# Second expert stage: relu, square and mask of every chunk on VectorE instead of every other chunk

**Trace summary.** The page is one execution under the profiler, slowest core; times in us unless marked ns, Lnnn a source line. Parts: engine busy times, 40 slices in busy tenths (PEclk is TensorE's granted clock), DMA queues, the critical chain, the costliest instruction groups (busy, mean ns, idle before and its releaser), DMA issues.

```text
span 1857.8 us, 25249 instructions
## 1 busy us (share of the span) xinstructions
PE 1649.1 (89%) x7956; PEld 1254.2 (68%) x7956; DVE 1214.2 (65%) x2874; ACT 954.0 (51%) x1854; POOL 639.9 (34%) x706
## 2 busy tenths in 40 slices
PE   6989997699999999999999888989889888888899
PEld 6979987477776767676767655666556555555565
DVE  5552446686768686867677857765357677777865
ACT  3612414566565656565655646565535555553532
POOL 2940302355554545454545432321002222211100
PEclk9989977799999999999999989999899999999999
DMA  5002001495423333333334462231000111112232
GB/s 89 1 2 25 1 6 39 126 207 130 100 94 92 92 91 94 89 97 89 98 87 120 125 167 69 71 85 35 18 18 24 29 29 29 46 35 73 86 103 92
DMA packets 131637, 134.83 MB, mean 73 GB/s; under 512 B 57106, under 2 KB 75794, under 8 KB 131506
## 3 DMA queue, kind: packets, MB, share of 16 engines
q1 hardware_dynamic: 121360, 132.29, 27.3%
q10 hardware_dynamic: 10146, 0.94, 0.5%
HBM read 127.87 MB, written 5.31 MB: 72 GB/s over the span
## 4 chain that ended last, share of the span: by engine, by line
PE 41%; DVE 19%; ACT 11%; issue 8%; POOL 3%; DMA 1%; SPq 1%; DVEq 0%; ACTq 0%; POOLq 0%
PE ypsum L1197 4%; PE flow_G L100 4%; PE flow_G L102 4%; PE flow_G L101 4%; DVE flow_a L1766 2%; DVE flow_a L1772 2%; PE flow_U L100 2%; DVE flow_phi L1550 2%; PE flow_U L102 2%; PE flow_U L101 2%; POOL flow_alo L1870 2%; PE ypsum L1178 2%; PE flow_U L1178 2%; ACT flow_ahi L1227 1%; PE flow_side L100 1%
## 5 line engine op out<-in xcount | busy, mean ns | idle before, releaser
L1870 POOL TENSOR_TENSOR flow_alo<-flow_a,flow_ahi 128x512 fp32r<-128x512 f32 x264 | 341.6, 1294 | 338.1 <-ACT flow_ahi L1227 337.6
L100 PE MATMUL flow_G<-xn_hi,flow_hi 128*128 128x512 f32 x520 | 280.7, 540 | 39.2 <-DVE flow_a L1766 20.7
L1766 DVE TENSOR_TENSOR flow_a<-flow_G,flow_mask 128x512 f32<-128x512 f32 x256 | 175.8, 687 | 162.2 <-ACT flow_G L1403 138.4
L1403 ACT ACTIVATE flow_G<-flow_G 128x512 f32<-128x512 f32 x256 | 149.0, 582 | 140.6 <-PE flow_G L102 140.0
L1772 DVE TENSOR_TENSOR flow_a<-flow_U,flow_a 128x512 f32<-128x512 f32 x296 | 204.6, 691 | 9.9
L101 PE MATMUL flow_G<-xn_lo,flow_hi 128*128 128x512 f32 x520 | 210.7, 405 | 0.0
L102 PE MATMUL flow_G<-xn_hi,flow_lo 128*128 128x512 f32 x520 | 210.2, 404 | 0.0
L1227 ACT ACTIVATE flow_ahi<-flow_a 128x512 fp32r<-128x512 f32 x264 | 165.3, 626 | 85.9 <-DVE flow_a L1772 84.4
L100 PEld LDWEIGHTS flow_G<-xn_hi,flow_hi 128*128 128x128 f32 x520 | 101.0, 194 | 105.4 <-issue 44.3
L100 PE MATMUL flow_U<-xn_hi,flow_hi 128*128 128x512 f32 x328 | 132.9, 405 | 17.4 <-DVE flow_a L1772 15.7
L101 PE MATMUL flow_U<-xn_lo,flow_hi 128*128 128x512 f32 x328 | 131.3, 400 | 0.0
(11 more groups left out here) (565 smaller groups left out, 3927.9 us busy)
## 6 DMA issues: line engine op xcount, KB each, us to landing
flow_mask<-mask_rows_top SPq DMA_DIRECT2D x512, 128.0 KB, 3.1
flow_mask<-mask_rows_top SPq DMA_DIRECT2D x64, 256.0 KB, 3.8
flow_mask<-mask_rows_zone SPq DMA_DIRECT2D x64, 256.0 KB, 3.2
flow_step_masks<-mask_rows_steps SPq DMA_DIRECT2D x32, 256.0 KB, 3.2
x<-in_L_attn_x SPq DMA_DIRECT2D x8, 256.0 KB, 5.6
flow_raw<-in_L_ffn_expert_gate_k SPq DMA_DIRECT2D x16, 128.0 KB, 3.6
flow_raw<-in_L_ffn_expert_up_k SPq DMA_DIRECT2D x16, 128.0 KB, 3.7
flow_raw<-in_L_ffn_expert_down_k SPq DMA_DIRECT2D x16, 128.0 KB, 4.1
```

What stands on the lines that cost most here:

```text
L100: pe.matmul(out, w_hi, x_hi, start=start, stop=False)
L1403: act.activation(gate, gate, ACT.Silu).then_inc(ev["r_done"], 1)
L1766: dve.tensor_tensor(out, G[at % 2].psum[:, :], weight, ALU.mult).then_inc(ev["t_done"], 1)
L1870: pool.tensor_tensor(alo[i][:, :], acts[i][:, :], ahi[i][:, :].bitcast(F32), ALU.subtract)\
```

**Old kernel.**

- median of 3 runs: 1855.2 us (1851.04 to 1855.59)
- profiled execution, its own time: 1859.51 us
- span of its profile: 1857.8 us
- mean granted clock of TensorE: 0.954
- busy: TensorE, VectorE, ScalarE, GpSimd: 1649.1, 1214.2, 954.0, 639.9 us
- chain that ended last, by engine: TensorE 41%, VectorE 19%, ScalarE 11%

**Task.**

```python
router_probs = jax.nn.sigmoid(einsum('td,ed->te', xf, router_w))
top_w, sel = jax.lax.top_k(router_probs, 2)
top_w = top_w / (top_w.sum(-1, keepdims=True) + 1e-20)
h = jnp.einsum('td,edw->etw', xf, W1e)
a = jnp.square(jax.nn.relu(h))
y = jnp.einsum('etw,ewd->etd', a, W2e)
out = jnp.einsum('etd,te->td', y, cw)      # cw holds top_w at the chosen experts, else 0
```

**Change tried.** The predicate that says which chunks are fused drops its condition on the chunk's number. Every place that asks it follows: ScalarE's `activate` and `squared` and GpSimd's `weighted` are issued for no chunk of this stage, VectorE's `fuse` for all 64, the gate bank of each chunk is claimed again only after its fused pair, and the down product and the reuse of a mask buffer wait for that pair. The kinds of the other three expert stages are not `relu2` and keep their instructions.

```diff
     def fused(self, c):
-        return self.kind == "relu2" and c % 2 == 1
+        return self.kind == "relu2"
```

**Effect.** The kernel now needs 0.71% more time.

The changed kernel takes 1869.64 us (median of 4 runs, 1868.28 to 1873.27) against 1855.39 us of the kernel before on the same chip: the ratio is 1.0071, with a 95% interval of 1.0048 to 1.0094. It is slower, by less than one per cent. The profiled execution has a span of 1866.7 us and a granted clock of 0.952.

The account below looks back on a forecast made before the run. The prediction took TensorE as nearest to its limit (busy 202.5 of 234 us), VectorE second (154.0). Two fullest VectorE stretches would grow by 2 x 5.4 = 10.8 us: 1855.2 + 10.8 = 1866 us, range 1855 to 1884.

Parts of the forecast that it names:

- VectorE's added time decides, since its order is fixed and TensorE waits for its attention steps: Second expert stage: 32 more chunks put 44.3 us on VectorE, whose order is fixed and whose attention steps TensorE waits for.
- The two stretches of 26 us in which VectorE is fullest keep their idle time and grow by what is added, 2 x 5.4 = 10.8 us, and the others absorb theirs: Second expert stage: stretches with VectorE busy 20.20 and 20.19 us keep 5.8 us idle; the kernel grows by 10.8 us.
- What is taken from ScalarE and GpSimd was mostly off the path: Second expert stage: removing 32 chunks' relus, squares and masks gains little, since GpSimd waited 71.5 us for squares.
- TensorE's weight loads already wait 7.8 us for the fused pair at the gate products: Second expert stage: TensorE's weight loads already wait 7.8 us for the second fused instruction, a sign that added VectorE work costs.
- The prediction's strongest way to a faster kernel: Second expert stage: gate banks and attention's ScalarE steps stop queueing, VectorE's idle time fills; 1852 us, chance of faster 0.07.

**Why the prediction was right, and where three of its steps missed.**

The prediction was 1866 us with a range of 1855 to 1884 and a chance of 0.74 for slower; the kernel takes 1869.6 us, 14.3 us more than before. The main cause of the loss is this: the added pair of instructions (1.38 us a chunk, 32 chunks) stands in VectorE's fixed order behind a wait for its gate product and ahead of attention steps that TensorE needs. An unused pair of nearly the same length, put beside the old path, cost 7.7 us when it waited for nothing (1862.8 us against 1855.1) and 28.9 us when VectorE first waited for the gate product (1882.5 us against 1853.6). The changed kernel loses less than that, 14.3 us, because ScalarE and GpSimd are rid of work.

- *VectorE's added time decides, since its order is fixed and TensorE waits for its attention steps.* Right as far as it goes, but the prediction counted the time of the new pairs and not the wait for the gate product that each brings along. With the same waits and none, one or both of the two instructions in the chunks that were moved the kernel took 1844.5 (four of the 32 chunks kept both there), 1853.0 and 1869.6 us. So behind the wait the pair's time in 28 chunks costs 25.1 us, and in 32 chunks beside the old path and without the wait it cost 7.7. Over the same matmuls, about 92 us of the kernel before, TensorE waited for VectorE for 10.0 us before and 23.2 us after, for 14.1 us with the waits and without the pairs, for 12.8 us with pairs that wait for nothing, and for 24.5 us with unused pairs behind their gate products. The wait alone was run only in a kernel that was also rid of the work on ScalarE and GpSimd, so its own cost beside the old path stays open. The Trainium skill, page "PSUM — Partial Sum Buffer", section "Engine vs sequencer instructions", says that the queues of ScalarE, VectorE and GpSimd are strictly first in, first out. The trace agrees: VectorE stood idle for 2.46 us (from 1211.8 to 1214.3 us) ahead of a new pair, while the addition behind that pair had had its operand since 1211.4 us.

- *The two stretches of 26 us in which VectorE is fullest keep their idle time and grow by what is added, 2 x 5.4 = 10.8 us, and the others absorb theirs.* Mis-sized. (5.4 us is the share of 26 us in the 212 us of the stage; over the nine stretches it would be 4.9.) The loss lies in one stretch of 92.5 us, where the attention of layer 2 stands between the chunks, and about half of it lies between the two, where nothing was expected. The same work took 112.0 us there after the change, 19.5 us more. VectorE's busy time grew by 14.9 us and all of it came back, and its idle time grew by 4.6 us although the estimate had held it constant. In the trace 5.7 us of it were back near the start of the third expert stage. With the change made only in groups 3 to 7, 20 of the 32 chunks, the whole loss was there (1875.7 us, ratio 1.0058 to 1.0152).

- *What is taken from ScalarE and GpSimd was mostly off the path.* This failed. The long wait of GpSimd for the squares (71.5 us on half of the slots) says that GpSimd had time, and nothing of what ScalarE's order behind those squares costs. With the pair left out in 28 of the 32 chunks, and next to nothing (two memsets of some 60 ns) in its place, the kernel took 1844.5 us, 10.6 us less than before. And the kernel that keeps the old path and has an unused pair beside it, which waits for the gate product and holds the bank, takes 1879.1 us, 9.5 us more than the changed one. Both put the gain at some 10 us; the first would put it too low by whatever the wait costs. So the near hit in the sum is luck in part: a loss of some 24 us was put at 10.8, and a gain of some 10 us at zero. How the gain divides between ScalarE and GpSimd was not tried.

- *TensorE's weight loads already wait 7.8 us for the fused pair at the gate products.* The wrong wait. After the change it is 4.4 us, and holding the gate bank until the unused pair ended moved the kernel by -3.4 us, with intervals that overlap. The waits that grew are those of TensorE for VectorE's attention steps, above all of the attention's product for VectorE's features, from 10.6 to 17.4 us on the weight loads. That one wait doesn't give the size of the loss: it is 17.3 us also in the kernel with the first instruction alone, which is no slower than the kernel before.

- *TensorE's clock* was not part of the sum. Over the same matmuls of the stretch above, TensorE was busy 85.8 us in place of 78.9, at a granted clock of 0.91 in place of 0.98. In one place it waited 5.70 us for the features, in place of 1.87, and the two matmuls behind the wait took 1.19 us in place of 0.67. TensorE was busy for 2.38 of the 6 us around that place, whose granted clock was 0.60, that is, for most of it at the lower of the two levels, 1.2 and not 2.4 GHz. The Trainium skill, page "TensorE: Matmul & The Clock Gate", section "What's actually happening", gives the lower level as that of an idle array; the trace agrees in this place. What the clock is worth in the 14.3 us was not isolated. The pair is not what sets it over the whole stretch, since it is 0.91 as well, with 84.3 us busy, in the kernel with the pair left out in 28 chunks. Over the whole kernel the estimate is small: the 18 executions of the kernel before have clocks of 0.952 to 0.958, and their spans fall by 0.93 us for each 0.001 more, loosely (correlation -0.58). The means of the clock, 0.9552 before and 0.9515 after, would then stand for 3.4 us.

- *The prediction's strongest way to a faster kernel* (the idle time ahead of the fused instructions fills up, and the attention's ScalarE steps no longer queue behind relus and squares) has a true half. The work that leaves ScalarE and GpSimd is worth the 10 us above, whichever of its waits that was. The first part does not hold, since the new pairs wait for gate products themselves: the unused pair cost 28.9 us behind a wait of its own and 7.7 us without one.

**What to carry to other kernels.**

Where an engine with a fixed order has idle time, ask whether the new work can run in it. Work that must wait for a late operand of its own brings that wait along and puts it in front of every step behind, so count the wait plus its time at each place where another engine needs the next step. And before work that leaves an engine is called free, look at the steps behind it in that engine's order, not at how long its consumer waited. A sum that comes out near the measured time can still hold two errors of ten microseconds with opposite signs; only runs that take the terms apart show that.

**What had not been expected of the hardware.**

- Two instructions of 679 ns that nobody waits for, added in 32 places, cost only 7.7 us for 43.5 us of added time, with VectorE busy 188.0 of 234 us there. One semaphore wait ahead of them raised that to 28.9 us.
- Runs of one and the same kernel spread, and the longer ones tend to show the lower granted clock: the 18 spans of the kernel before go from 1845.8 to 1856.1 us, and those of the kernel with the change in groups 3 to 7 from 1859.3 us at a clock of 0.954 to 1877.0 us at 0.948. So a difference of 5 us between two single runs of this program says little.
